# A graph-attention aggregation on one core: the float32 product of weighted edge values with the one-hot source matrix, split into two rounded passes

## The diff under test

The product `vs` stays float32. ScalarE now copies it into a rounded `vs_hi`, GpSimd subtracts that from `vs` into a rounded `vs_lo`, and TensorE multiplies first `vs_hi` and then `vs_lo` by `scatter`, which is stored rounded. GpSimd's loops are unrolled, with the subtraction of pair i-1 behind the product of pair i. Each of `vs`, `vs_hi` and `vs_lo` has two buffers.

```diff
-    scatter = sb("all", "scatter", [P, ET, T])
+    scatter = sb("all", "scatter", [P, ET, T], F32R)
...
+    vs_hi = [sb("rows", f"vs_hi{i}", [P, 2 * ET, D], F32R) for i in range(2)]
+    vs_lo = [sb("rows", f"vs_lo{i}", [P, 2 * ET, D], F32R) for i in range(2)]
...
-        def rows(i, par):
-            if valid(i):
-
-                ge(pool, yt_ps, i - 1)
-                nc.gpsimd.tensor_tensor(vs[par][:, :, :].rearrange("p g (h d) -> p (g h) d", h=NH),
...
+        def product(i):
+
+            ge(pool, vs_high, i - 1)
+            ge(pool, vs_split, i - 1)
+            nc.gpsimd.tensor_tensor(vs[i % 2][:, :, :].rearrange("p g (h d) -> p (g h) d", h=NH),
+                                    values[:, i].rearrange("p g (h d) -> p (g h) d", h=NH),
+                                    attn_k[:, i].unsqueeze(2).to_broadcast([P, 2 * ET * NH, DH]), ALU.mult).then_inc(vs_ready, 1)
+
+        def low(i):
+
+            pool.wait_ge(vs_high, i + 1)
+            ge(pool, yt_ps, i - 1)
+            nc.gpsimd.tensor_tensor(vs_lo[i % 2][:, :, :], vs[i % 2][:, :, :], vs_hi[i % 2][:, :, :].bitcast(F32),
+                                    ALU.subtract).then_inc(vs_split, 1)
+
+        for h in range(2):
+
+            pool.wait_ge(soft_dve, SOFT_ATTN[h])
+            pool.wait_ge(v_ready, (h + 1) * NK // 2)
+            k0 = h * NK // 2
+            for i in range(k0, k0 + NK // 2):
+                product(i)
+                if i > k0:
+                    low(i - 1)
+            low(k0 + NK // 2 - 1)
...
         def rows(i, par):
+            if valid(i):
+
+                act.wait_ge(vs_ready, i + 1)
+                ge(act, yt_ps, i - 1)
+                ge(act, vs_split, i - 1)
+                nc.scalar.copy(vs_hi[par][:, :, :], vs[par][:, :, :]).then_inc(vs_high, 1)
             if valid(i - 2):
...
-                pe.wait_ge(vs_ready, i)
+                pe.wait_ge(vs_split, i)
                 ge(pe, yt_ready, i - 2)
                 for b in range(2):
-                    for j in range(ET):
-                        last = mm(ps_y[1 - par][:, b * T:(b + 1) * T], vs[1 - par][:, b * ET + j, :], scatter[:, j, :],
-                                  j == 0, j == ET - 1)
+                    n = 0
+                    for part in (vs_hi[1 - par], vs_lo[1 - par]):
+                        for j in range(ET):
+                            last = mm(ps_y[1 - par][:, b * T:(b + 1) * T], part[:, b * ET + j, :], scatter[:, j, :],
+                                      n == 0, n == 2 * ET - 1)
+                            n += 1
```

More of the change, by code:

```diff
@@ L254, in build @@
     soft_dve, soft_act, soft_pe = sem("soft_dve"), sem("soft_act"), sem("soft_pe")
-    vs_ready = sem("vs_ready")
+    vs_ready, vs_high, vs_split = sem("vs_ready"), sem("vs_high"), sem("vs_split")
     yt_ps, yt_ready = sem("yt_ps"), sem("yt_ready")
```

## The computation

```python
    def _L1_gnn_ref(H, W_lin, W_val, a, W_out, A0, src, dst):   # 32 graphs, 256 nodes, 128 features, 4 heads, 256 edges
        Xq = (H @ W_lin.T).reshape(bt, n, h, dh)
        Xv = (H @ W_val.T).reshape(bt, n, h, dh)
        ...
        ex = jnp.exp(e_t - m[src])
        denom = jax.ops.segment_sum(ex, src, num_segments=n)
        attn = ex / denom[src]
        Vt = Xv[:, dst].transpose(1, 0, 2, 3)
        Y = jax.ops.segment_sum(attn[..., None] * Vt, src, num_segments=n)
        Y = Y.transpose(1, 0, 2, 3).reshape(bt, n, d)
        return Y @ W_out.T
    ...
    x = _layernorm(x + _L1_gnn_ref(x, ...), axis=-1)
```

## Baseline

| | us |
|---|---|
| median of three runs (lowest, highest) | 515.69 (515.24, 516.47) |
| span of the profiled execution | 513.2 |
| TensorE busy | 461.2 (90%) |
| VectorE busy | 382.2 (74%) |
| ScalarE busy | 309.3 (60%) |
| GpSimd busy | 194.6 (38%) |

### Its profile

How to read it: one execution, slowest core, us unless ns; L and a number is a source line. 1 busy time by engine, 2 the same in 40 slices (tenths; PEclk the granted TensorE clock), 3 DMA queues, 4 the chain that set the end, 5 groups by cost and what they waited for, 6 DMA issues and landing times. The chain is left out here.

```text
span 513.2 us, 7673 instructions
## 1 busy us (share of the span) xinstructions
PE 461.2 (90%) x2418; PEld 386.3 (75%) x2418; DVE 382.2 (74%) x721; ACT 309.3 (60%) x446; POOL 194.6 (38%) x151
## 2 busy tenths in 40 slices
PE   6999996998799799899999899999279999988992
PEld 5999995766578587678889588887158888977992
DVE  2777776578638648858767548888799999678886
ACT  4667655777645544745345633355867886634897
POOL 3444565255634334243132366444032322123430
PEclk9999999999899899999999999999579999989998
DMA  6612210000000000000000000000122210000223
GB/s 197 196 60 61 51 52 1 1 1 0 0 1 0 0 0 0 0 1 0 2 1 1 0 1 0 1 0 0 42 61 63 63 61 1 0 1 1 86 102 140
DMA packets 8520, 16.06 MB, mean 31 GB/s; under 512 B 1456, under 2 KB 1840, under 8 KB 8240
## 3 DMA queue, kind: packets, MB, share of 16 engines
q1 hardware_dynamic: 8496, 15.75, 9.7%
HBM read 11.56 MB, written 4.19 MB: 31 GB/s over the span
## 5 line engine op out<-in xcount | busy, mean ns | idle before, releaser
L568 ACT ACTIVATE gate<-ps,bias_gate 128x1024 f32<-128x1024 f32 (+1 forms) x115 | 118.4, 1083 | 48.8 <-PE ps L1014 45.9
L847 DVE TENSOR_TENSOR gate<-gate,tanh_c 128x1024 f32<-128x1024 f32 (+1 forms) x31 | 44.6, 1438 | 65.1 <-ACT tanh_c L591 64.4
L1014 PE MATMUL ps<-hT_hi,wl_hi 128*128 128x512 f32 (+2 forms) x230 | 75.2, 409 | 14.6 <-ACT gate L568 11.6
L591 ACT ACTIVATE tanh_c<-cell 128x1024 f32<-128x1024 f32 (+1 forms) x32 | 32.9, 1029 | 75.3 <-DVE cell L843 60.5
L464 POOL TENSOR_TENSOR h_rec_lo<-gate,h_rec_hi 128x1024 fp32r<-128x1024 f32 (+1 forms) x16 | 44.6, 2785 | 83.6 <-DVE h_rec_hi L850 83.6
L468 POOL TENSOR_TENSOR hT_lo<-gate,hT_hi 128x512 f32 (+2 forms) x30 | 48.0, 1622 | 74.2 <-DVE hT_hi L853 74.2
L1014 PE MATMUL ps<-hT_hi,wl_lo 128*128 128x512 f32 (+2 forms) x230 | 73.6, 402 | 0.0
L1014 PE MATMUL ps<-hT_lo,wl_hi 128*128 128x512 f32 (+2 forms) x230 | 69.5, 402 | 0.6 <-POOL hT_lo L468 0.6
L1014 PEld LDWEIGHTS ps<-hT_hi,wl_hi 128*128 128x128 f32 x230 | 42.0, 191 | 30.2 <-ACT gate L568 10.9
L1014 PEld LDWEIGHTS ps<-hT_lo,wl_hi 128*128 128x128 f32 x230 | 43.7, 193 | 12.3 <-POOL hT_lo L468 1.3
L1014 PEld LDWEIGHTS ps<-hT_hi,wl_lo 128*128 128x128 f32 x230 | 44.0, 193 | 10.9
(11 more groups left out here) (162 smaller groups left out, 993.0 us busy)
## 6 DMA issues: line engine op xcount, KB each, us to landing
xs<-in_x SPq DMA_DIRECT2D x32, 256.0 KB, 2.6
out<-res SPq DMA_DIRECT2D x14, 256.0 KB, 2.0
wl_raw<-in_WihT SPq DMA_DIRECT2D x1, 1024.0 KB, 5.0
wl_raw<-in_WhhT SPq DMA_DIRECT2D x1, 1024.0 KB, 5.3
out<-res_last SPq DMA_DIRECT2D x2, 256.0 KB, 2.0
adjT_raw<-in_adjT SPq DMA_DIRECT2D x1, 256.0 KB, 2.8
adj_raw<-in_adj SPq DMA_DIRECT2D x1, 256.0 KB, 2.8
layers_raw<-in_layers SPq DMA_DIRECT2D x1, 192.5 KB, 3.9
```

What stands on the lines that cost most here:

```text
L568: nc.scalar.activation(flat(gate[g][par], nw), ps[:, 2 * g:2 * g + 2, 0:nw * HB], GATE_FUNC[g], bias=bias_gate[:, p - 1, r:r + 1]).then_in ...
L591: nc.scalar.activation(flat(tanh_c[par], st["nw"]), flat(cell[cell_slot(st, par)], st["nw"]), ACT.Tanh).then_inc(tanh_ready, 1)
L847: nc.vector.tensor_tensor(go, go, flat(tanh_c[par], nw), ALU.mult).then_inc(h_ready, 1)
L1014: return nc.tensor.matmul(out_, lhsT, rhs, start=start, stop=stop, skip_group_check=True)
```

## Timing with the edit

Change in run time: +0.89%.

The changed kernel takes 520.06 us (median of five runs, 519.55 to 521.3) against 515.69 before: a ratio of 1.0089, with a 95% interval from 1.0068 to 1.011, so 3.5 to 5.7 us more. The profiled execution has a span of 518.2 us (before 513.2).

What follows compares the result with a forecast made beforehand. The prediction took TensorE as the limit before, and ScalarE and VectorE together as setting the step after. It summed 515.7 + 1.7 (steps) + 2.6 (head) to about 520.0 us, range 516.6 to 526.0.

Steps and rivals of the forecast that it cites:

- the limit changes hands: Full pipeline of the last stage: ScalarE's rounding copy, about 0.48 us, lifts its step from 2.21 to about 2.70, over TensorE's 2.62.
- how much TensorE gains: Scatter product on TensorE: rounded operands take about half the time, 0.87 us less a pair, leaving about 1.75 us needed.
- the cost of the steps: Some ten full steps of about 2.85 us, against 2.62 before: +1.2 to +2.5 us, entered in the sum as 1.7.
- VectorE's share of a step: Full steps: GpSimd's work holds VectorE's small shift for an estimated 0.3 to 0.5 us a step.
- the cost of the head: Start of the last stage: late first copy, copies and subtractions in series, second softmax held on VectorE; +2 to +3 us.
- The start itself: Head: ScalarE's first copy queues behind the second exponential, so the first scatter product moves from 457.74 to about 463 us.
- the step that let the second softmax hide it: Head: much of the early start was waiting for the second softmax anyway, so the delay costs only +2 to +3 us.
- the top of its range: Whole last stage: 526.0 us, for TensorE, now with gaps, losing its full clock.

## Review

### Why the prediction was right in its total and wrong in its split

**The cause.** The kernel became 4.4 us slower (520.06 against 515.69) mainly at the head of the rows stage. The first scatter product moved from 457.74 to 462.55 us of the span, and the first result row came 4.73 us later into the stage (22.60 us against 17.87, counted from the first turning of softmax weights), out of 5.18 us by which the profiled stage grew. Counted by the starts of TensorE's scatter products instead, 4.06 us lie ahead of pair 5 and 1.26 in the ten steps behind it. With the split kept in the first four pairs alone the kernel took 518.74 us (3.3 more than the kernel before beside it), and its stage was 3.69 us longer than before, none of it in those ten steps; with the split in the other twelve alone it took 517.57 (1.9 more), and its stage was 1.42 longer. In the traces the two add up to the whole; the intervals of the two times overlap.

**Right: the limit changes hands.** The prediction said that ScalarE's added copy (0.48 us in a full pipeline) would lift its step to about 2.70 us, over TensorE's 2.62, and that TensorE's gain would then be worth nothing. After the change ScalarE is busy for 14.00 of 14.00 us between 490 and 504, its steps there are 2.73 us on average (491.88 to 502.82, four steps), and TensorE waits for the low part in each.

**Missed: how much TensorE gains.** A saving of 0.87 us a pair was expected on TensorE. From the start of a scatter product to that of the product behind it the time fell from 1.73 us to 1.05, so 0.68. It lies off the path, and changed nothing in the total.

**Missed: the cost of the steps.** The prediction put the steps at +1.2 to +2.5 us, with a step of 2.85 us set by ScalarE and VectorE together. Nine steps cost 0.59 us by the result rows, and ten cost 1.26 by the scatter products. The two marks differ mainly because one result row before came 3.54 us behind the last, while TensorE kept to 2.62 us. The term that was mis-sized is VectorE's share of a step: the new step is 2.73 us, ScalarE's alone. VectorE's shift takes 0.6 us in most steps (0.16 unhindered), but ScalarE, busy throughout, did not wait for it. Unforeseen was one step of 3.23 us between scatter products, where GpSimd passes from its first loop to its second and runs two products in a row ahead of a subtraction.

**Missed: the cost of the head.** It was put at +2 to +3 us, on the ground that much of the early start was waiting for the second softmax anyway. It cost 4.73 us by the first result row, or 4.06 by the scatter product of pair 5. The start itself was placed well (about 463 expected, 462.55 measured). What failed is the step that let the second softmax hide it. VectorE had the softmax's weights at 468.03 us, 1.2 later than before, but TensorE turned them at 471.07, 4.2 later: in its queue they stand behind the third scatter product and the first output product, and these had become the last to come. Of the 4.73 us, 4.36 lie ahead of this turning. Three things made those products late:

- *The order on ScalarE.* The first copies stand behind the second exponential. With two copies ahead of it the first scatter product started at 459.49 us and the profiled stage was 2.04 us shorter than the changed kernel's; the kernel took 518.75 us, 1.3 less, with intervals that overlap.
- *Products and subtractions in series on GpSimd.* Pairs 1 and 2 follow 2.8 and 2.4 us apart, each behind one of both (1.05 and 1.29 us alone). GpSimd also holds VectorE: with the copies moved ahead, TensorE waited 2.16 us for VectorE's softmax, and an operation with two inputs from SBUF took 1.32 us instead of 0.42.
- *TensorE's clock.* It was at half (0.50 granted, 1.2 GHz) from 457 to 469 us (0.62 in the 2 us after that), while TensorE was busy for 0.64 of the first 4 us. Before, with TensorE busy for 3.69 of them, it was full from 461 on. At half clock the third scatter product takes 1.88 us up to the start of the next product, at full clock 1.05. With extra matmuls in TensorE's gaps the clock was full from 463 us on, and the profiled stage, that of the fastest of four runs, was 1.26 us shorter, but the kernel's time, 519.76 us, does not differ beyond its spread: the clock's part is not confirmed. The prediction had named the clock only as the top of its range, for the whole stage; in the full pipeline it stayed at 1.00.

That the predicted time, 520.0 us, was met to 0.1 us is luck. By the result rows the head cost 2.1 us more than the 2.6 in the sum, and the steps 1.1 less than the 1.7: two errors that cancel in part. What they leave, 0.9 us of the profiled stage, does not show in the total because the medians differ by 4.4 us where the two profiled stages differ by 5.18.

**What stays open.** How far the three parts of the head add up was not tried: the copies were not moved with the clock held at the same time. What GpSimd's hold of VectorE costs by itself is seen in the trace and was not isolated by a run. Of the 1.42 us with the split in the last twelve pairs alone, an unknown part comes from the passage between the two ways of multiplying in that kernel. Each stage time is that of one profiled execution.

### What to carry to other kernels

Before taking work off the busiest engine, add the new helper operations to the step of each engine that gets them: here 0.48 us on an engine with 0.4 us to spare used up the whole gain. Then walk through the start of the pipeline in queue order: an operation put behind a late one in its queue delays the first item by all of that wait, and a start that seems hidden behind other work isn't, where that work's next step stands behind the delayed items in a third queue. And measure head and steps by more than one mark: here the steps cost 0.6 us by one and 1.3 by another.

### What the runs showed of the hardware

VectorE's small `shift`, with both inputs in SBUF, waited out a whole GpSimd operation: it took 0.16 us with GpSimd idle, and 1.14 us when it started just behind a subtraction, ending with it (484.73 and 484.72 us), from the timeline of the changed kernel:

```profile
483.44 1.28 POOL L503 TENSOR_TENSOR vs_lo<-vs,vs_hi 128x512 fp32r<-128x512 f32 x1
483.59 1.14 DVE L1002 SCALAR_TENSOR_TENSOR shift<-mv,rstd 128x4 f32<-128x4 f32 x1
```

The residual addition, with one input in PSUM, took 0.65 us under GpSimd's product and 0.66 without. This agrees with the Trainium skill, "SBUF — State Buffer", section "SBUF: two separate sides", by which a GpSimd operation that reads SBUF and a VectorE operation with two SBUF inputs share one pair of ports that goes to whoever starts first for the whole instruction.
